# Experts' hidden layer computed transposed from copied weights, with zeroing and padding moved

**Profile.** How to read it: one execution, slowest core, us unless ns; L and a number is a source line. 1 busy time by engine, 2 the same in 40 slices (tenths; PEclk the granted TensorE clock), 3 DMA queues, 4 the chain that set the end, 5 groups by cost and what they waited for, 6 DMA issues and landing times. The chain is left out here.

```text
span 1638.2 us, 46800 instructions
## 1 busy us (share of the span) xinstructions
PE 1535.1 (94%) x18592; PEld 1084.4 (66%) x18592; DVE 947.1 (58%) x2387; ACT 405.3 (25%) x896; POOL 862.4 (53%) x1051
## 2 busy tenths in 40 slices
PE   5998999999999999999999999999975999999896
PEld 3776677777767677777777777767753555565454
DVE  6655565666666665656666665656662333333487
ACT  1121222122222222122222122121212444444211
POOL 6443555556464565555465555555443444444465
PEclk9998999999999999999999999999987999999998
DMA  5011100000000100000000100000002222222354
GB/s 187 2 32 42 34 9 28 12 24 15 21 15 22 34 7 30 12 24 15 21 15 21 35 7 30 12 25 14 16 21 62 65 68 68 65 68 68 100 180 148
DMA packets 57892, 68.64 MB, mean 42 GB/s; under 512 B 10160, under 2 KB 42290, under 8 KB 57424
## 3 DMA queue, kind: packets, MB, share of 16 engines
q1 hardware_dynamic: 48336, 45.90, 9.1%
q0 software_dynamic: 8480, 17.13, 3.3%
q10 hardware_dynamic: 864, 2.63, 0.5%
HBM read 37.48 MB, written 28.66 MB: 40 GB/s over the span
## 5 line engine op out<-in xcount | busy, mean ns | idle before, releaser
L504 POOL TENSOR_TENSOR qd<-q_sb,q_decay 128x512 f32<-128x512 f32 (+3 forms) x512 | 427.0, 865 | 387.8 <-ACT q_sb L435 382.0
L435 ACT ACTIVATE q_sb<-ps_qg,bq_sb 128x512 f32<-128x512 f32 x128 | 87.9, 687 | 659.6 <-PE ps_qg L244 659.6
L1038 POOL DMA_INDIRECT y_dram<-ye,xs x136 | 133.6, 982 | 154.2 <-DVE ye L1027 143.5
L788 DVE TENSOR_TENSOR att<-ps_a,mask 128x512 int32<-128x512 int32 x256 | 164.6, 685 | 46.0 <-PE ps_a L270 46.0
L253 PEld LDWEIGHTS ps_kv<-wv_sb,xnT 128*128 128x128 f32 x1024 | 124.7, 192 | 94.0 <-DVE kd L622 94.0
L799 DVE SCALAR_TENSOR_TENSOR state<-state,pw,ps_s 64x256 f32<-64x256 f32 x256 | 122.6, 479 | 105.4 <-PE ps_s L288 103.6
L634 DVE TENSOR_TENSOR v_sb<-ps_kv,bv_sb 128x512 f32<-128x512 f32 x128 | 88.3, 690 | 142.2 <-PE ps_kv L253 142.2
L559 POOL DMA_INDIRECT xs_dram<-erows,slot x128 | 126.3, 987 | 68.8 <-issue 34.9
L253 PE MATMUL ps_kv<-wv_sb,xnT 128*128 128x128 f32 x1024 | 145.6, 285 | 7.6 <-DVE kd L622 7.6
L305 PE MATMUL ps_y<-wo_sb,og 128*128 128x128 f32 x1024 | 146.4, 286 | 0.0
L244 PE MATMUL ps_qg<-xnT,wq_sb 128*128 128x512 f32 x256 | 143.4, 642 | 1.0 <-issue 1.0
(11 more groups left out here) (184 smaller groups left out, 2162.8 us busy)
## 6 DMA issues: line engine op xcount, KB each, us to landing
xs<-xs_dram SPq DMA_DIRECT2D x144, 66.0 KB, 1.8
state<-y_dram SPq DMA_DIRECT2D x16, 512.0 KB, 3.7
x_in<-x SPq DMA_DIRECT2D x16, 256.0 KB, 3.4
x_res<-x SPq DMA_DIRECT2D x16, 256.0 KB, 3.2
x_dram<-erows SPq DMA_DIRECT2D x16, 256.0 KB, 2.8
kbar<-x_dram SPq DMA_DIRECT2D x16, 256.0 KB, 3.9
out<-v_sb SPq DMA_DIRECT2D x16, 256.0 KB, 2.2
xs_dram<-pad SPq DMA_DIRECT2D x39, 66.0 KB, 1.9
```

Of the source, the lines that this page charges most:

```text
L504: last = pool.tensor_tensor(qd[a][:, u], q_sb[:, u, :, BL * a:P], decay, ALU.mult)
L788: dve.tensor_tensor(att[:, h].bitcast(I32), ps_a[h][:].bitcast(I32), mask[:].unsqueeze(1).to_broadcast([P, NB, P]), ALU.bitwise_and)\
L1038: pool.indirect_dma_start(out=y_dram, out_offset=bass.IndirectOffsetOnAxis(xs[:, v, P:P + 1].bitcast(U32), 0), in_=ye[:, v, :], in_offset= ...
```

**Timings so far.**

- median of 3 runs: 1640.55 us (1638.68 to 1640.6)
- profiled execution: 1639.9 us, span 1638.2 us
- busy share PE / DVE / ACT / POOL: 94% / 58% / 25% / 53%
- expert stage, 1240 to 1520 us: PE busy: 256.2 of 280 us
- the same: DVE, ACT, POOL busy: 91.7, 118.6, 129.7 us
- start, 0 to 30 us: PE busy: 11.95 us
- granted clock of those two: 0.98 and 1.00

**Reference program.**

```python
# x: (8, 1024, 128) float32; 16 heads of 64, 8 experts, hidden 256, top 2
x = layernorm(x + attn(x))        # attn: layernorm, then a decayed linear-attention scan:
#   h = alpha * h + k (outer) v ; o = q @ h ; y = (o * silu(gate)) @ WO.T + bO ; returns x + y
x = layernorm(x + ffn(x))
def ffn(x):
    shared = (silu(x @ sw1) * (x @ sw2)) @ sw3
    probs = softmax(x @ rw + rb); w, idx = top_k(probs, 2); w = w / sum(w)
    h = silu(x @ ew1[e]) * (x @ ew2[e])     # for each expert e
    routed = sum over the two chosen e of w[e] * (h @ ew3[e])
    return shared + routed
```

**Patch.** The expert's up weights are copied for each tile into one of two buffers, the first half by ScalarE, the second by VectorE, both of which now read the expert numbers into registers. The up projection is four matmuls with the copied weights as the stationary operand and the transposed rows as the moving one, so the hidden rows come out transposed and the product goes straight to `hT`. Apart from the experts, the zeroing of the first state moves from GpSimd to VectorE, that of the second into GpSimd's first group, and 39 writes of padding are spread over groups 1 to 14.

```diff
--- before.py
+++ after.py
@@ -212,12 +212,15 @@
                 sp.dma_start(flat(x_in), x[g + 1]).then_inc(x_loaded, 16)
                 save(g)
 
+            def padding(first, last):
+                for i in range(first, last):
+                    sp.dma_start(xs_dram[NEXP * REGION + P * i:NEXP * REGION + P * i + P, :], pad[:]).then_inc(padded, 16)
+
             group(0)
             sp.wait_ge(pool_tables, 1)
-            for i in range(PADS - 1):
-                sp.dma_start(xs_dram[NEXP * REGION + P * i:NEXP * REGION + P * i + P, :], pad[:]).then_inc(padded, 16)
             for g in range(1, G - 1):
                 group(g)
+                padding((PADS - 1) * (g - 1) // (G - 2), (PADS - 1) * g // (G - 2))
             residual(G - 1)
             save(G - 1)
 
@@ -536,9 +539,6 @@
             last_pad = NEXP * REGION + P * (PADS - 1)
             pool.dma_start(xs_dram[last_pad:last_pad + P, :], pad[:]).then_inc(scattered, 16)
 
-            for half in range(HALVES):
-                pool.memset(state_of[half][:], 0.0).then_inc(state_zero, 1)
-
             reciprocal_root(x_shifted, x_stats, 0, mv, ve, rstd, xneg, xbias, x_rstd)
             pool.wait_ge(tables, 1)
             pool.tensor_tensor(alpha[:], euler[:], negated[:], ALU.pow).then_inc(pool_tables, 1)
@@ -580,6 +580,8 @@
                         pool.wait_ge(x_doubled, g + 1)
                         pool.tensor_tensor(xb[:], xb[:], bo_sb[:].unsqueeze(1).to_broadcast([P, NB, P]), ALU.add)\
                             .then_inc(xb_done, 1)
+                    if p == 3 and first:
+                        pool.memset(state_of[1][:], 0.0).then_inc(state_zero, 1)
                     if p == 4 and g < G - 1:
                         reciprocal_root(x_shifted, x_stats, g + 1, mv, ve, rstd, xneg, xbias, x_rstd)
 
@@ -637,6 +639,7 @@
 
             for i in range(2):
                 dve.memset(ps_a[i][:], 0.0).then_inc(a_masked, 1)
+            dve.memset(state_of[0][:], 0.0).then_inc(state_zero, 1)
             x_statistics(0)
             dve.wait_ge(x_parts, 1)
             aggregate(bst, mv, x_stats)
@@ -667,10 +670,10 @@
             dve.tensor_tensor(to_end[:, :, 1], pw[:, 6, 0], pw[:, 5, 0], ALU.mult)
             dve.tensor_copy(to_end[:, :, 2], pw[:, 6, 0])
             then(dve.tensor_copy(to_end[:, :, 3], pw[:, 5, 0]))
+            dve.tensor_copy(spread, to_end[:].unsqueeze(3).to_broadcast([P, NP, NBL, BL])).then_inc(spread_done, 1)
             dve.wait_ge(small_loaded, 16 * len(small))
+            k_decayed(0, 0, 0)
             dve.wait_ge(consts, ALL_CONSTS)
-            dve.tensor_copy(spread, to_end[:].unsqueeze(3).to_broadcast([P, NP, NBL, BL])).then_inc(spread_done, 1)
-            k_decayed(0, 0, 0)
             v_biased(0, 0, 0)
             dve.wait_ge(spread_T, 1)
             then(dve.tensor_copy(kbar_decay[:, 0:NB], ps_o[:]))
@@ -877,15 +880,15 @@
 
         phase = ctx.enter_context(ExitStack())
         xs = sb("xs", [P, RING, ROW])
-        xT, eh = sb("xT", [P, 2, P]), sb("eh", [P, 2, FF])
-        act1, hT = sb("act1", [P, 2, FF]), sb("hT", [P, 2, MH, P])
-        ye = sb("ye", [P, RING, P])
+        xT, up_now = sb("xT", [P, 2, P]), sb("up_now", [P, 2, 2 * FF])
+        act1, hT = sb("act1", [P, 2, MH * P]), sb("hT", [P, 2, MH, P])
+        ye = state_of[0][:, 0:2].rearrange("p n b t -> p (n b) t")
         ps_x, ps_up, ps_h, ps_out = [ps_t, ps_s], [ps_qg, ps_kv], ps_a, [ps_o, ps_y]
 
         xs_loaded, y_sent = ([sem(f"{n}{u}") for u in range(RING)] for n in ("xs_loaded", "y_sent"))
-        xsT_ready, xsT_done, up_ready, act_done, eh_done = (sem(n) for n in (
-            "xsT_ready", "xsT_done", "up_ready", "act_done", "eh_done"))
-        hT_ready, hT_done, down_ready, ye_done = (sem(n) for n in ("hT_ready", "hT_done", "down_ready", "ye_done"))
+        xsT_ready, xsT_done, up_ready, act_done = (sem(n) for n in ("xsT_ready", "xsT_done", "up_ready", "act_done"))
+        w1_copied, w2_copied = sem("w1_copied"), sem("w2_copied")
+        hT_done, down_ready, ye_done = (sem(n) for n in ("hT_done", "down_ready", "ye_done"))
 
 
 
@@ -894,6 +897,11 @@
         def nth(i, u):
 
             return (i - u) * (16 // RING) + 16
+
+        def experts_of_ring(engine, j, tiles):
+
+            packed = engine.value_load(tile_pack[0:1, bass.ds(j, 1)], min_val=0, max_val=(1 << EBITS * RING) - 1)
+            return [engine.snap((packed >> (EBITS * k)) & (NEXP - 1), min_val=0, max_val=NEXP - 1) for k in range(tiles)]
 
         def slots_of(engine, body):
             def several(j):
@@ -932,23 +940,15 @@
                 pe.wait_ge(xsT_done, at_least(i - 1))
                 pe.transpose(ps_x[u % 2][:, 0, :], xs[:, u, 0:P], ident[:]).then_inc(xsT_ready, 1)
 
-            def experts_of_ring(j, tiles):
-
-                packed = pe.value_load(tile_pack[0:1, bass.ds(j, 1)], min_val=0, max_val=(1 << EBITS * RING) - 1)
-                return [pe.snap((packed >> (EBITS * k)) & (NEXP - 1), min_val=0, max_val=NEXP - 1) for k in range(tiles)]
-
-            def rows_up(i, u, e):
+            def rows_up(i, u):
                 pe.wait_ge(xsT_done, i + 1)
-                pe.wait_ge(eh_done, at_least(i - 1))
-                pe.matmul(bank(ps_up[u % 2]), xT[:, u % 2, :], up_sb[:, e].rearrange("p w f -> p (w f)"), start=True, stop=True)\
-                  .then_inc(up_ready, 1)
-
-            def hidden_T(i, u):
-                pe.wait_ge(eh_done, i + 1)
+                pe.wait_ge(w1_copied, i + 1)
+                pe.wait_ge(w2_copied, i + 1)
                 pe.wait_ge(hT_done, at_least(i - 1))
-                for m in range(MH):
-                    last = pe.transpose(bank(ps_h[u % 2])[:, P * m:P * m + P], eh[:, u % 2, P * m:P * m + P], ident[:])
-                last.then_inc(hT_ready, 1)
+                for f in range(2 * MH):
+                    last = pe.matmul(bank(ps_up[u % 2])[:, P * f:P * f + P], up_now[:, u % 2, P * f:P * f + P], xT[:, u % 2, :],
+                                     start=True, stop=True)
+                last.then_inc(up_ready, 1)
 
             def rows_down(i, u, e):
                 pe.wait_ge(hT_done, i + 1)
@@ -958,19 +958,16 @@
                 last.then_inc(down_ready, 1)
 
             rows_T(0, 0)
-            first = experts_of_ring(0, LAG)
-            rows_up(0, 0, first[0])
+            rows_up(0, 0)
             rows_T(1, 1)
-            rows_up(1, 1, first[1])
+            rows_up(1, 1)
             rows_T(2, 2)
-            hidden_T(0, 0)
             def several(j):
-                experts_of = experts_of_ring(j, RING) + experts_of_ring(j + 1, LAG)
+                experts_of = experts_of_ring(pe, j, RING)
                 for k in range(RING):
                     i, u = j * RING + (LAG + k), (LAG + k) % RING
-                    rows_up(i, u, experts_of[k + LAG])
+                    rows_up(i, u)
                     rows_T(i + 1, (u + 1) % RING)
-                    hidden_T(i - 1, (u - 1) % RING)
                     rows_down(i - LAG, (u - LAG) % RING, experts_of[k])
 
             several(0)
@@ -986,39 +983,52 @@
 
             def silu(i, u):
                 act.wait_ge(up_ready, i + 1)
-                act.wait_ge(eh_done, at_least(i - 1))
+                act.wait_ge(hT_done, at_least(i - 1))
                 act.activation(act1[:, u % 2, :], bank(ps_up[u % 2])[:, 0:FF], ACT.Silu).then_inc(act_done, 1)
 
-            def hidden_T(i, u):
-                act.wait_ge(hT_ready, i + 1)
-                act.wait_ge(down_ready, at_least(i - 1))
-                act.activation(hT[:, u % 2].rearrange("p m t -> p (m t)"), bank(ps_h[u % 2])[:, 0:FF], ACT.Copy).then_inc(hT_done, 1)
-
+            def weights(i, u, e):
+                act.wait_ge(up_ready, at_least(i - 1))
+                act.activation(up_now[:, u % 2, 0:FF], up_sb[:, e, 0, :], ACT.Copy).then_inc(w1_copied, 1)
+
+            first = experts_of_ring(act, 0, LAG + 1)
+            weights(0, 0, first[0])
             rows_T(0, 0)
+            weights(1, 1, first[1])
             silu(0, 0)
             rows_T(1, 1)
+            weights(2, 2, first[2])
             silu(1, 1)
             rows_T(2, 2)
-            hidden_T(0, 0)
-
-            def slot(i, u):
-                rows_T(i + 1, (u + 1) % RING)
-                hidden_T(i - 1, (u - 1) % RING)
-                silu(i, u)
-
-            slots_of(act, slot)
+
+            for j in range(TILES // RING):
+                experts_of = experts_of_ring(act, j, RING)[LAG + 1:] + experts_of_ring(act, j + 1, LAG + 1)
+                for k in range(RING):
+                    i, u = j * RING + (LAG + k), (LAG + k) % RING
+                    rows_T(i + 1, (u + 1) % RING)
+                    weights(i + 1, (u + 1) % RING, experts_of[k])
+                    silu(i, u)
 
         @block.vector
         def _(dve):
             def hidden(i, u):
                 dve.wait_ge(act_done, i + 1)
-                dve.wait_ge(hT_ready, at_least(i - 1))
```

(22 more changed lines are left out.)

**After the run.** Run time went down by 0.53%.

The kernel after takes 1631.91 us (1631.44 to 1632.88, five runs) against 1640.6 us before in the same comparison: the ratio is 0.9947, interval 0.9936 to 0.9958. It is 8.7 us faster, the direction that had been given a chance of 0.34; the forecast was 1642 us, and the time lies inside the range of 1627 to 1654. The profiled execution has a span of 1629.9 us (1638.2 before).

What follows compares the result with a forecast made beforehand. The prediction took TensorE to bound the kernel in the expert stage, with a new chain through ScalarE closing after the change. Its sum was 1640.6 + 4 - 4 + 1, about 1642 us, range 1627 to 1654.

Steps and rivals of the forecast that it cites:

- The step that failed: Padding writes: spreading them takes traffic from the start and delays a residual load now and then, +1 us.
- The start: Kernel start: GpSimd's two zeroings hold it until 13.25 us; moving them brings the first projection up to 6 us earlier, about -4 us.
- allowance: At the start: contention of the two engines and the weights' loads reduce a gain of up to 6 us to about 4.
- The expert stage: Expert stage: longer tiles +12 us, shorter group beginnings -8 us, about +4 us in all.
- The new chain: Expert tile: transpose, ScalarE's copies of rows and next weights, up matmuls; 1.98 us against 1.89, +0.09 x 136 = +12 us.
- TensorE's own work: Expert stage: without the two hidden transposes it falls to about 1.65 us a tile, an estimate.
- Beginnings of a group of eight: Expert stage, 17 places: TensorE's register work shrinks and partly overlaps the new wait, about -0.45 us each, -8 us.
- VectorE's register work: Expert stage, where a group of eight begins: VectorE's own register work, like ScalarE's, hides mostly; no size given.
- The other side as forecast: Expert stage: early weight copy on ScalarE drops the chain to 1.85 us, kernel about 1624 us; chance of faster 0.34.
- The three terms: Whole kernel: expert stage +4 us, start -4 us and padding +1 us, added to 1640.6 us.

**Why the prediction was wrong on the sum and right on the mechanism of the expert stage.**

**The main cause of the measured outcome** is the block of 31 padding writes. In the kernel before, SyncE issued them ahead of the loads of `x_res` for group 1 and `x_in` for group 2, and the kernel lost about 10 us to that: TensorE waited 7.01 us, and its granted clock was 0.50 for the next 8 us, which at half rate are some 4 us more (estimate). With the padding spread alone, the kernel before took 1629.93 us in place of 1640.93; with the block kept whole but behind the two loads it took 1631.55 in place of 1640.91. The gains of padding and zeroing exceed the loss in the expert stage, and so the change is faster.

**The step that failed** was the one on the padding, which read: spreading the padding "takes traffic from the start and delays a residual load now and then: +1 us". Spreading it alone measured -11.0 us. The writes were taken for work of the first microseconds, from their place in the source. But the save of group 0's rows, which stands ahead of them in SyncE's queue, is issued at 113.29 us, and the writes follow it from 113.95 on, 0.55 us each. The prediction does not look at the stretch from 100 to 200 us, where TensorE had 92.4 busy us of 100, with 99.4 in the next hundred; there GpSimd's wait of 11.83 us for the load of `x_res` stands in the open. The Trainium skill, DMA: Bandwidth & Descriptors, in the section "Anatomy of one DMA — SWDGE (gpsimd) path", says that "any semaphore wait happens on the issuing sequencer before dispatch". The trace agrees for SyncE's queue: the save that waits there holds the writes behind it, until 113.95 us here.

**The start**, where the zeroing of the two states had held up GpSimd, was forecast at -4 us: up to 6 us, less an allowance for contention of the two engines and for the loads of the weights. It gave 5.7 us in the trace of the whole change, and with the zeroing moved alone the kernel took 1634.13 us in place of 1640.93. The mechanism was right, the term too small: the allowance was hardly needed. The first projection did come only 5.2 us earlier (13.67 us for 18.85), since ScalarE's step ahead of it waited until 12.79 us, by the trace for the load of a bias; the second projection had the 5.7 us. VectorE's zeroing (2.85 to 6.32 us) ran beside GpSimd's small operations, which kept their times, and the statistics ended 0.41 us later (7.46 us for 7.05). Before, GpSimd's zeroing (6.27 to 13.25 us) did hold VectorE: a scaling of 8 columns that began at 7.37 us lasted 5.91 us, and 0.14 us in the kernel after. By the Trainium skill, SBUF — State Buffer, section "SBUF: two separate sides", VectorE in its two-port modes and GpSimd take one shared pair of ports as an exclusive lock; the 5.91 us agree with it.

**The expert stage** was forecast at +4 us. It took 7.6 us more by the trace, and the kernel with the experts' change alone took 1650.33 us in place of 1640.93. The new chain was right: transpose, ScalarE's copy of the rows, its copy of the weights, up matmuls. The tile was put at 1.98 us, 0.09 above the old one; it measured 2.02 to 2.03, mostly because the copy from SBUF takes 0.42 us, where the sum had used the 0.38 us of a copy out of PSUM. The estimate of TensorE's own work, 1.65 us, was confirmed: with the weights copied ahead of the rows on ScalarE, a common tile took 1.64 us and the kernel 1592.6. Beginnings of a group of eight were put at -0.45 us each; the rows compared give -0.74 (2.39 us where it was 2.99, beside common tiles of 2.02 and 1.88). The prediction had VectorE's register work hidden for the most part; at these beginnings TensorE's last wait, 0.71 us, is for VectorE's copy.

**The other side as forecast** had ScalarE issue the weight copy early enough to shorten the chain to 1.85 us, and the kernel at 1624 us. The kernel became faster, but not that way: with the padding and the zeroing put back and the experts' change kept, it was 9.4 us slower than before. The three terms, experts, start and padding, were put at +4 - 4 + 1 = +1 us; by the trace they are +7.6 - 5.7 - 10.4 = -8.5 us. The padding's term turned the sign: with it at +1, the other two measured would have left the kernel 2.9 us slower.

**What to carry to other kernels.**

SyncE issued in order: the two loads went out at 130.97 and 131.45 us behind the block of 31 writes, and at 114.01 and 114.60 us with the block behind them. Place a block of instructions by when what stands ahead of it in its queue is released, not by where it stands in the source, and ask what stands behind it; a long block whose result is needed late goes behind the loads that are needed soon. Before a new copy is added to an engine that has idle time, look at what it stands behind in that engine's queue: the same copy cost 0.4 us a common tile in one place (2.03 us for 1.64), while in the other TensorE did not wait for it there. And look at every stretch in which the bounding engine is less than fully busy, even for a part of the change that seems to be housekeeping.

**What the runs showed of the hardware beyond that.**

A stall of 7 us, in SyncE's block of padding, cost about 10.4: when TensorE came back from it, its granted clock was 0.50 (1.2 GHz) in two windows of 5 and 3 us, eight matmuls took 2.08 us for 1.12, and only from 143 us on did the window show 0.99. In the expert stage eight recorded matmuls of 128 columns with eight weight loads took the room of two of 512 columns (0.97 and 0.95 us to the next instruction's start), so the swap of stationary and moving operand was free for TensorE. VectorE's copy of 256 columns took 0.28 or 0.29 us in nearly every tile of the kernel after, and 0.38 to 0.52 us in 67 of 139 tiles of the run with the weights copied ahead of the rows. All 67 slow copies began 0.58 to 0.73 us after the start of an indirect write by GpSimd, and none of the 72 others did; no experiment moved the one against the other, so the cause is not shown.
